# Layer norm statistics of batches 2 to 7 computed by ScalarE with running sums

## What was changed

For batches 0 and 1 nothing is changed. For batches 2 to 7 VectorE's 8 `bn_stats` and 8 `bn_aggr` go. ScalarE instead runs, for each of the 8 tiles, an Identity with a running sum over the row, in the two slots in which VectorE took its statistics. VectorE turns the sums of a batch into negative means with one small operation. Three slots after the first sums ScalarE runs a Square with the negative mean as bias and a running sum, again four tiles in each of two slots. The square root comes one slot later than before and divides by 128 in its scale; VectorE's scales come one slot later and have one small operation more. The waits for the loads of x move from VectorE to ScalarE.

```diff
@@ -1040,9 +1045,30 @@
                 s_.copy(code[:, t % CODE_RING, run, :], rank_ps[:]).then_inc(code_read, 1)
 
             def deviation(g):
-                act.wait_ge(var_ready, g + 1)
                 cols = slice(g * BT, (g + 1) * BT)
-                s_.activation(std[:, cols], mean_sb[:, cols, 1], ACT.Sqrt, bias=eps[:]).then_inc(std_ready, 1)
+                if g < SUMMED_FROM:
+                    act.wait_ge(var_ready, g + 1)
+                    s_.activation(std[:, cols], mean_sb[:, cols, 1], ACT.Sqrt, bias=eps[:]).then_inc(std_ready, 1)
+                else:
+                    act.wait_ge(squares_made, g - SUMMED_FROM + 1)
+                    s_.activation(std[:, cols], mean_sb[:, cols, 1], ACT.Sqrt, bias=eps[:],
+                                  scale=1.0 / C).then_inc(std_ready, 1)
+
+            def sum_rows(g, first, last):
+                if first == 0 and g > SUMMED_FROM:
+                    act.wait_ge(squares_made, g - SUMMED_FROM)
+                for col in range(g * BT + first, g * BT + last):
+                    ins = s_.activation(waste[:, col % BT, :], x_sb[:, col, :], ACT.Identity, accum_out=mean_sb[:, col, 0:1])
+                if last == BT:
+                    ins.then_inc(sums_made, 1)
+
+            def sum_squares(g, first, last):
+                act.wait_ge(means_made, g - SUMMED_FROM + 1)
+                for col in range(g * BT + first, g * BT + last):
+                    ins = s_.activation(waste[:, col % BT, :], x_sb[:, col, :], ACT.Square, bias=n_shift[:, col:col + 1],
+                                        accum_out=mean_sb[:, col, 1:2])
+                if last == BT:
+                    ins.then_inc(squares_made, 1)
 
             def next_tiles(g, first, last):
                 if first == 0:
@@ -1173,7 +1199,16 @@
                         if now == code_slot(t, run):
                             keep_code(t, run)
                 for g in range(1, B):
-                    if now == stats_slot(g) + 4:
+                    if g >= SUMMED_FROM:
+                        if now == stats_slot(g) and g in (2, 5):
+                            act.wait_ge(x_in[2 if g == 2 else 3], 16)
+                        for half in range(2):
+                            tiles = (half * BT // 2, (half + 1) * BT // 2)
+                            if now == stats_slot(g) + half:
+                                sum_rows(g, *tiles)
+                            if now == stats_slot(g) + 3 + half:
+                                sum_squares(g, *tiles)
+                    if now == stats_slot(g) + (4 if g < SUMMED_FROM else 5):
                         deviation(g)
                     for k in range(4):
                         if now == parts_slot(g) + k:
@@ -1230,16 +1265,30 @@
                     ins = v.bn_aggr(mean_sb[:, g * BT + a, :], nst[:, a, :])
                 ins.then_inc(var_ready, 1)
 
+            def means(g):
+                cols = slice(g * BT, (g + 1) * BT)
+                dve.wait_ge(sums_made, g - SUMMED_FROM + 1)
+                v.tensor_scalar(n_shift[:, cols], mean_sb[:, cols, 0], -1.0 / C, None,
+                                ALU.mult).then_inc(means_made, 1)
+
             def scales(g):
                 cols = slice(g * BT, (g + 1) * BT)
+                if g >= SUMMED_FROM:
+                    dve.wait_ge(means_made, g - SUMMED_FROM + 1)
+                    v.tensor_scalar(mean_sb[:, cols, 0], n_shift[:, cols], -1.0, None, ALU.mult)
                 dve.sem_clear(stat_steps)
                 dve.wait_ge(std_ready, g + 1)
                 v.reciprocal(rstd[:, cols], std[:, cols]).then_inc(stat_steps, 1)
                 dve.wait_ge(stat_steps, 1)
                 v.tensor_scalar(n_scale[:, cols], rstd[:, cols], SCALE, None, ALU.mult).then_inc(stat_steps, 1)
                 dve.wait_ge(stat_steps, 2)
-                v.scalar_tensor_tensor(n_shift[:, cols], mean_sb[:, cols, 0], -1.0, n_scale[:, cols], ALU.mult,
-                                       ALU.mult).then_inc(scale_ready, 1)
+                if g < SUMMED_FROM:
+                    v.scalar_tensor_tensor(n_shift[:, cols], mean_sb[:, cols, 0], -1.0, n_scale[:, cols], ALU.mult,
+                                           ALU.mult).then_inc(scale_ready, 1)
+                else:
+                    dve.wait_ge(squares_made, g - SUMMED_FROM + 1)
+                    v.tensor_tensor(n_shift[:, cols], n_shift[:, cols], n_scale[:, cols],
+                                    ALU.mult).then_inc(scale_ready, 1)
 
             def low_part(g):
                 if g >= 2:
@@ -1527,15 +1576,17 @@
                         if t > 0 and now == edges_slot(t, half):
                             edges(t, half)
                 for g in range(1, B):
-                    if now == stats_slot(g):
-                        if g in (1, 2, 5):
-                            dve.wait_ge(x_in[{1: 1, 2: 2, 5: 3}[g]], 16)
-                        statistics(g, 0, BT // 2)
-                    if now == stats_slot(g) + 1:
-                        statistics(g, BT // 2, BT)
-                    if now == stats_slot(g) + 2:
-                        aggregates(g)
-                    if now == stats_slot(g) + 5:
+                    if g < SUMMED_FROM:
+                        if now == stats_slot(g):
+                            dve.wait_ge(x_in[1], 16)
+                            statistics(g, 0, BT // 2)
+                        if now == stats_slot(g) + 1:
+                            statistics(g, BT // 2, BT)
+                        if now == stats_slot(g) + 2:
+                            aggregates(g)
+                    elif now == stats_slot(g) + 2:
+                        means(g)
+                    if now == stats_slot(g) + (5 if g < SUMMED_FROM else 6):
                         scales(g)
                     if now == parts_slot(g) + 6:
                         low_part(g)
```

More of the change, by code:

```diff
@@ L123 @@
 LATE = 12
+SUMMED_FROM = 2
 LATE_TURNS = (-7, -3, -2, -1)
@@ L305, in maxima_and_tokens @@
         std = sb("std", [P, TILES])
+        waste = sb("waste", [P, BT, C], F16)
         n_scale = sb("n_scale", [P, TILES])
@@ L407, in maxima_and_tokens @@
         scale_ready = sem("scale_ready")
+        sums_made = sem("sums_made")
+        means_made = sem("means_made")
+        squares_made = sem("squares_made")
         next_made = sem("next_made")
```

## What the kernel has to compute

```python
def _layernorm(x, axis=-1, eps=1e-05):
    m = jnp.mean(x, axis=axis, keepdims=True)
    v = jnp.var(x, axis=axis, keepdims=True)
    return (x - m) / jnp.sqrt(v + eps)
...
x = x + _L0_gnn_ref(adj, _layernorm(x, axis=-1), L0_gnn_W, L0_gnn_b)
x = x + _L0_ffn_ref(_layernorm(x, axis=-1), L0_ffn_gate_w, ...)
```

## Where the time went without the edit

| | before |
|---|---|
| time, median of 3 runs (lowest to highest) | 1036.39 us (1034.47 to 1036.71) |
| profiled execution, its own time | 1037.94 us |
| its span | 1035.8 us |
| TensorE busy | 820.0 us (79%) |
| VectorE busy | 783.2 us (76%) |
| ScalarE busy | 557.4 us (54%) |
| GpSimd busy | 408.3 us (39%) |

### One profiled run, no edit

One profiled execution on the slowest core, in us unless ns is written; L12 is line 12 of the kernel. 1 busy time (PEld: TensorE's weight loads), 2 busy tenths in 40 slices (PEclk: granted clock), 3 DMA queues, 4 the chain that ended last, 5 costly groups with the idle time before them and its releaser, 6 DMA issues. The chain is left out here.

```text
span 1035.8 us, 17162 instructions
## 1 busy us (share of the span) xinstructions
PE 820.0 (79%) x4909; PEld 472.7 (46%) x4909; DVE 783.2 (76%) x2008; ACT 557.4 (54%) x1273; POOL 408.3 (39%) x386
## 2 busy tenths in 40 slices
PE   4788899979999998999998799862048888887552
PEld 1333444434544544545444344452047787776110
DVE  4667889887789897879887878768137777765398
ACT  5564754744764762765863356432026565554486
POOL 0000000740003684123475057756617777777000
PEclk9999999989999998999998899985569999999697
DMA  6453222322123322322321011182113333332673
GB/s 210 155 170 115 88 76 82 102 64 82 62 62 102 100 82 67 85 100 62 105 70 35 21 31 46 49 247 72 54 46 102 106 103 103 104 97 82 183 214 101
DMA packets 97120, 99.36 MB, mean 96 GB/s; under 512 B 12857, under 2 KB 71362, under 8 KB 96898
## 3 DMA queue, kind: packets, MB, share of 16 engines
q1 hardware_dynamic: 81682, 70.22, 23.0%
q0 software_dynamic: 12480, 26.63, 8.2%
q10 hardware_dynamic: 2864, 1.39, 0.5%
HBM read 70.72 MB, written 27.48 MB: 95 GB/s over the span
## 5 line engine op out<-in xcount | busy, mean ns | idle before, releaser
L1282 DVE TENSOR_TENSOR best<-unit_ps,best 128x1024 f32<-128x1024 f32 x144 | 175.5, 1220 | 83.5 <-PE unit_ps L882 82.8
L1085 ACT ACTIVATE chain_ps<-chain_ps 128x512 f32<-128x512 f32 x288 | 163.1, 580 | 119.3 <-PE chain_ps L851 118.7
L749 POOL DMA_INDIRECT rows_in<-token_rows,slot x128 | 140.2, 1095 | 133.3 <-DVE slot L1488 97.0
L881 PE MATMUL unit_ps<-shared,parts 128*128 128x512 f16 x448 | 171.3, 382 | 6.0 <-DVE best L1282 3.0
L1972 POOL DMA_INDIRECT chosen_rows<-o_sb,target x144 | 144.6, 1004 | 69.1 <-issue 36.1
L882 PE MATMUL unit_ps<-shared,parts 128*128 128x512 f16 x448 | 170.9, 381 | 0.0
L736 POOL DMA_INDIRECT heavy_got<-scaled_table,heavy_nbr x100 | 118.4, 1184 | 98.9 <-DVE heavy_nbr L1363 69.6
L840 PE MATMUL chain_ps<-shared,parts 128*128 128x512 f16 x320 | 125.3, 392 | 4.5 <-ACT chain_ps L1085 3.1
L841 PE MATMUL chain_ps<-shared,parts 128*128 128x512 f16 x320 | 125.3, 392 | 0.0
L1040 ACT CAST shared<-rank_ps 128x512 f16<-128x512 f32 x120 | 70.8, 590 | 93.9 <-PE rank_ps L816 89.0
L2037 ACT ACTIVATE hT<-h_ps,params_at 128x128 f32<-128x128 f32 x288 | 82.4, 369 | 70.7 <-PE h_ps L1998 69.3
(11 more groups left out here) (206 smaller groups left out, 1313.9 us busy)
## 6 DMA issues: line engine op xcount, KB each, us to landing
adj_sb<-in_adj_t SPq DMA_DIRECT2D x31, 1024.0 KB, 5.3
x_in<-rows_in SPq DMA_DIRECT2D x144, 65.0 KB
got<-chosen_rows SPq DMA_DIRECT2D x31, 256.0 KB, 3.2
scaled_table<-n_next SPq DMA_DIRECT2D x8, 512.0 KB, 3.3
out<-y SPq DMA_DIRECT2D x16, 256.0 KB, 2.2
chosen_rows<-o_sb,target POOLq DMA_INDIRECT x144, 2.3
rows_in<-token_rows,slot POOLq DMA_INDIRECT x128, 2.4
shared<-in_L_ffn_w SPq DMA_DIRECT2D x1, 2048.0 KB, 8.7
```

The costliest lines, as they stand in the source:

```text
L749: pool.indirect_dma_start(out=rows_in, in_=m_all[:, q * GT + a, :], in_offset=None, out_offset=bass.IndirectOffsetOnAxis(ap=slot[:, q % SL ...
L881: t_.matmul(dst, parts[:, h, HI, run, :], m, start=(run == runs[0]), stop=False)
L1085: s_.activation(chain_ps[:, bank, :], chain_ps[:, bank, :], ACT.Relu).then_inc(relued, 1)
L1282: v.tensor_tensor(mine, unit_ps[n % 2][:], mine, ALU.max).then_inc(unit_used, 1)
```

## Expected

TensorE and VectorE were taken as close to full, with ScalarE overrunning its idle time. A loss of 14 to 20 us less perhaps 4 us of relief gave about 12 net: 1036.4 + 12 = 1048 us, range 1033 to 1064.

## On the chip

Slower: a run takes 0.98% more time than it did.

The kernel after the change takes 1047.05 us (median of 4 runs, 1045.77 to 1047.58) against 1036.55 us before on the same chip (median of 4, 1034.47 to 1039.05). The ratio is 1.0098, 95% interval 1.0077 to 1.0118: about 10.5 us more.

The account below looks back on a forecast made before the run.

Parts of the forecast that it names:

- What bounds the stretch: From 190 to 220 us TensorE (29.7 of 30 us) and VectorE (27.6) are close to full; ScalarE has 10.3 us spare.
- What the passes cost: Batches 2 to 7: 0.41 us a ScalarE pass plus 0.1 to 0.2 us for the sum, 50 to 58 us in all.
- Where the loss arises: ScalarE overruns 6 to 9 us at batches 4 and 5, again at 6 and 7; 14 to 20 us lost in all.
- What VectorE's relief gives back: Removing VectorE's statistics returns perhaps 4 us of its 12, since ScalarE then sets the pace in the same slots.
- the 12 us: VectorE work saved: 14.2 us of statistics and aggregates for six batches, less about 2 us for new small operations.
- The way to the other side: Passes near 0.41 us fit ScalarE's idle time, VectorE passes on most of its 12 us: about 1027 us; faster, chance 0.17.

## Afterwards

### Why the time rose, and where the prediction was right or wrong

Some terms first. The kernel's first half is cut into 176 slots, and in each ScalarE applies two relus that the chain matmuls of the next slot wait for. A pass is one of the 96 new ScalarE instructions over 128 x 128 that sum a row (Identity) or its squares (Square). The lag is by how much later VectorE's maximum of a slot starts than in the kernel before.

**The cause.** The main cause of the 10.5 us is ScalarE's added work standing in front of results that TensorE waits for, relus above all. With the passes alone added to the kernel before, VectorE keeping its statistics, the kernel took 1046.2 us (ratio 1.0082); with the whole change but without the passes, 1037.2 us (0.9999). With the statistics of batches 4 to 7 alone moved, it took 1047.7 us (1.0106): the loss belongs to the two stretches, 187 to 227 us and 348 to 391 us of the span after the change, in which the passes of two batches meet the normalizing and splitting of another one. There TensorE was 99% and 97% busy before. From 80 to 560 us its chain matmuls' wait for relus grew from 0.4 to 5.6 us, and all its waits for ScalarE from 12.9 to 21.9 us.

**What bounds the stretch: half right.** The prediction named TensorE and VectorE as both close to full. TensorE was the bound; VectorE, 92% busy from 190 to 220 us, was not. With VectorE's statistics taken away and no passes added, nothing was gained (1037.2 us against 1037.4).

**What the passes cost: over-sized.** Forecast: 0.5 to 0.6 us a pass, 8 to 10 us a batch. Measured: 0.29 us (Identity) and 0.39 us (Square), reading the accumulator included, 5.4 us a batch. The forecast took 0.41 us from an Identity whose scale and bias are tiles, and put 0.1 to 0.2 us on top for reading the sum, a term for which no row of the kernel before stood. The new Identity has neither: its row lasts 304 ns, the Square with a bias tile 394 ns. The Trainium skill (page "ScalarE: Activation LUTs", section "What ACT_TABLE_LOAD costs") gives 186 ns plus 0.833 ns for each element with immediate operands and 93 ns more for each per-partition pointer operand; for 128 elements I estimate 293 and 386 ns from these figures, and this trace agrees within 4% (304 and 394 ns). The read of the accumulator, a row of 192 to 197 ns, overlaps with the passes around it and adds only 0.09 us between the starts (0.20 us from a pass to its read, 0.09 us from there to the next pass).

**Where the loss arises: the place right, the reckoning not.** Forecast: ScalarE overruns by 6 to 9 us in the stretch of batches 4 and 5, again for 6 and 7, and about 1 us for each of batches 2 and 3; relus start late and the chain matmuls wait. Measured: 5.2 and 5.7 us, 1.9 us for batches 2 and 3 together, read from the lag, and chain matmuls that waited for relus. The forecast's reckoning, work added less ScalarE's idle time, would with the true 10.8 us for two batches leave almost nothing over 11.3 us of idle time (slots 46 to 57); yet 5 us were lost. Order explains it: ScalarE takes its work in program order, so passes that stand ahead of a relu delay it even though idle time comes later. So the size came out near because the passes were taken for nearly twice their cost, which is luck. In the second stretch relus are only a part: TensorE's waits for all results of ScalarE grew by 3.1 us, and eight matmuls at the lower clock behind the longest wait add 1.7 us.

Two runs moved the passes. Spread one to a slot they took 1042.8 us, and four at once but away from the normalizing 1044.1 us, and in both the growth of the lag at slots 47 to 58 and 90 to 103 was gone. What they still lost in their traces is only in part the passes. Both edits had put the scales of some batches only one slot ahead of the normalizing that reads them; ScalarE waited 0.9 us for them each time (two and four times), and TensorE behind it. Where the scales came five slots ahead there was no such wait. With four passes at once these late scales make up 5.4 us of the steps in the lag, and the passes themselves 0.3 to 0.6 us a batch; with one pass to a slot it is 2.6 us, and small steps of 0.3 to 0.6 us at four or more slots. How little the moved passes would cost with the scales kept well ahead was not measured.

**What VectorE's relief gives back: wrong.** The step was "VectorE's relief gives back perhaps 4 us of its 12". It gives back nothing: 0.9999 with an interval of 0.9985 to 1.0013, at most about 1.6 us. Even the 12 us were high: VectorE's busy time fell by 9.6. The way to the other side, 1027 us by VectorE's relief, was therefore closed however cheap the passes were. The row that it rests on, VectorE busy for 9.9 of 10 us from 120 to 130 us, is also not of batch 2, whose statistics run from 75 to 83 us, but of batch 3; from 70 to 80 us VectorE is busy for 8.1 us and from 80 to 90 us for 7.3.

**The sum.** 1048 us forecast, 1047.05 measured. This closeness is in part luck: a loss of 14 to 20 us was too large, since the passes are cheaper, and the 4 us of relief that were taken off do not exist; the two errors partly cancel. The net of these terms is 10 to 16 us, and 12 is a little under its middle. What the lag loses in the slots comes to 5.2 + 5.7 + 1.9 = 12.8 us, of which about 4.5 us are given back where fewer matmuls than in the kernel before ran at the lower clock and where VectorE's wait for gathered rows fell away, as described below (1.5 us at slots 58 to 61, 1.6 at 103 to 105, 1.4 in the last slots), with 0.6 us already there at slot 10 and 0.8 us by slot 90. That makes 9.7 us; 9.6 are read at slot 175, and the two profiled executions differ by 9.6 us in their own times.

### What to carry to other kernels

Before work is moved from a busy engine to an idler one, find out which of the two the bottleneck waits for: an engine can be 92% busy and give back nothing when relieved, and another can be 69% busy and be one step from setting the pace. On an engine that executes in program order, idle time is no room by itself; count what stands in the queue just ahead of the instruction that others wait for. And when a step of a chain between two engines is moved, keep its distance to its reader: scales one slot ahead of their reader cost a wait of 0.9 us each time, scales five slots ahead cost none. Two cheap runs settle such a case: the new work alone, added without taking the old away, and the old work taken away with the new left out.

### What the runs showed of the hardware

Stretches at the lower clock behind a pause of TensorE shift the lag in both directions. In the kernel before it waited 6.67 us for VectorE at slot 60; the granted clock over 230 to 240 us was 0.60, and its matmuls had rows of 0.63 us, with starts 0.43 us apart, instead of 0.38 and 0.22 us, until 238 us. That is the lower of its two levels, 1.2 instead of 2.4 GHz. TensorE's timeline of the kernel before:

```profile
232.10 0.59 PE L919 MATMUL unit_ps<-heavy_chosen,heavy_parts 128*128 128x512 f16 x1 [6.67 <-DVE heavy_parts L1378]
...
233.77 0.63 PE L840 MATMUL chain_ps<-shared,parts 128*128 128x512 f16 x1
234.19 0.63 PE L841 MATMUL chain_ps<-shared,parts 128*128 128x512 f16 x1
...
237.61 0.56 PE L882 MATMUL unit_ps<-shared,parts 128*128 128x512 f16 x1
238.00 0.38 PE L881 MATMUL unit_ps<-shared,parts 128*128 128x512 f16 x1
```

The run with the passes alone gave back 3.3 us of its lag between slots 58 and 61. Of the same 14 matmuls only 7 ran at the lower level, and 7 x 0.21 us is 1.5 us; another 1.8 us is a wait of VectorE for gathered rows, which the kernel before had at slot 58 and the lagging kernel did not.

Over the whole slot phase 85 of 2264 such matmuls had rows of 0.50 us or longer in the kernel before, 83 after the change, and 44 in the profiled run of the kernel with one tile in each slot, whose own time was 1034.66 us at a granted clock of 0.935 while its median is 1042.84 us: 41 x 0.21 us is 8.6 us. So its scatter is of the size that these episodes explain. One such episode can also follow a wait that a placement itself causes, as the eight matmuls behind the relu waits at 386.7 us after the change and at 263.9 us with the passes moved away from the normalizing. Why two placements fall now into one pattern of episodes and now into another was not settled.
